# Keys and queries of local attention made two turns ahead on TensorE

## What was changed

TensorE's keys and queries become a function. Those of chunk c + 1 are issued behind the first of chunk c's three turns, thus two turns before that chunk's first turn, and ahead of the scores of chunk c - 1. Those of a unit's first chunk are issued behind the last `wo` of the lane's preceding unit, ahead of the wait for the eviction; those of a lane's very first chunk stand before its Gak matmuls. No other engine's program is changed, nor any wait of a bank.

```diff
+            def keys_queries(i, c):
+
+                if c == 0:
+                    e.wait_ge(*at(dve, "x", i))
                 Bk, Bq = self.cond2_ring(wk, 43 * i + 2 * c), self.cond2_ring(wk, 43 * i + 2 * c + 1)
...
                 self.cond2_ring_free(e, wk, i, 2 * c)
                 mm3(e, Bk[:], wk_, [x[:] for x in xr], True, True).then_inc(*inc(pe, "k", i, c))
                 self.cond2_ring_free(e, wk, i, 2 * c + 1)
                 mm3(e, Bq[:], wq, [x[:] for x in xr], True, True).then_inc(*inc(pe, "q", i, c))
-                yield
+            if i:
+                e.wait_ge(*at(a, "G", i - 1))
+            else:
+                keys_queries(0, 0)
+            for k, b in enumerate(un):
+                mm(e, Bs[96:112, k * 128:k * 128 + 128], self.Gak[:, b, :], self.X[:, b, :], k == 0, True)
+            for c in range(8):
+                yield
+                if c < 7:
+                    keys_queries(i, c + 1)
                 yield
                 if c:
                     scores(c - 1)
...
-            for c in (6, 7):
-                wo(c)
-                yield
+            wo(6)
+            yield
+            wo(7)
+            if i < 3:
+                keys_queries(i + 1, 0)
+            yield
             yield
```

## The program it belongs to

```python
q = (x @ WQ_w + WQ_b).reshape(Bx, Lx, nh, d)          # nh = 16 heads, d = 64
k = (x @ WK_w + WK_b).reshape(Bx, Lx, nh, d)
ak = (ax @ WK_w + WK_b).reshape(Bx, 1, nh, d)         # one key of the condition
av = (ax @ WV_w + WV_b).reshape(Bx, 1, nh, d)
pad_k = jnp.pad(k, ((0, 0), (1, 1), (0, 0), (0, 0)))
k_shift = jnp.stack([pad_k[:, t:Lx + t] for t in range(3)], axis=3)
K = jnp.concatenate([akb, k_shift], axis=3)           # 4 keys for each step
V = jnp.concatenate([avb, k_shift], axis=3)           # the values are the keys
scores = jnp.einsum('blhd,blhjd->blhj', q, K) / jnp.sqrt(jnp.float32(d))
alphas = jax.nn.softmax(scores, axis=-1)
att = jnp.einsum('blhj,blhjd->blhd', alphas, V).reshape(Bx, Lx, nh * d)
return att @ WO_w + WO_b
```

## Where the time went without the edit

| | before |
|---|---|
| time, median of 3 runs | 2283.95 us (2283.27 to 2293.73) |
| profiled execution, its own time | 2286.56 us |
| span of the profile | 2284.8 us |
| PE busy | 2012.3 us (88%) |
| DVE busy | 1706.1 us (75%) |
| ACT busy | 1007.3 us (44%) |
| POOL busy | 459.7 us (20%) |
| mean granted clock of TensorE | 0.944 |

### Its profile

How to read it: one execution, slowest core, us unless ns; L and a number is a source line. 1 busy time by engine, 2 the same in 40 slices (tenths; PEclk the granted TensorE clock), 3 DMA queues, 4 the chain that set the end, 5 groups by cost and what they waited for, 6 DMA issues and landing times.

```text
span 2284.8 us, 62451 instructions
## 1 busy us (share of the span) xinstructions
PE 2012.3 (88%) x25678; PEld 1278.4 (56%) x25755; DVE 1706.1 (75%) x3808; ACT 1007.3 (44%) x2835; POOL 459.7 (20%) x794
## 2 busy tenths in 40 slices
PE   7888889998887888787799999985999789999998
PEld 5555544444453343343567677763666456677776
DVE  3443489999955787777788888843989668888887
ACT  2333236666553121221455555542554445555554
POOL 2211000000000434235102122243332111212200
PEclk9999799999878999898899999997999999999999
DMA  2000000000010000000311111106554211111111
GB/s 61 4 3 4 2 1 1 1 1 1 1 38 15 0 1 1 1 1 0 103 51 48 40 48 44 39 3 127 107 103 78 65 39 40 43 44 44 44 57 37
DMA packets 76037, 76.60 MB, mean 34 GB/s; under 512 B 15756, under 2 KB 57060, under 8 KB 74180
## 3 DMA queue, kind: packets, MB, share of 16 engines
q1 hardware_dynamic: 71848, 70.11, 12.6%
q10 hardware_dynamic: 3904, 2.49, 0.4%
HBM read 60.09 MB, written 11.82 MB: 31 GB/s over the span
## 4 chain that ended last, share of the span: by engine, by line
PE 22%; DVE 19%; ACT 6%; issue 5%; DMA 1%; ACTq 1%; POOL 1%; SPq 1%; DVEq 0%; POOLq 0%
PE B L85 22%; DVE work L2108 4%; DVE hr L2072 3%; DVE work L2116 3%; DVE work L107 2%; ACT hr L103 2%; ACT ltc L103 2%; ACTq L2395 1%; ACT catt L103 1%; DVE lth L107 1%; DMA work<-work 1%; ACT work L103 1%; DVE lpq L107 1%; DVE lh L107 1%; DVE gr L1922 1%
## 5 line engine op out<-in xcount | busy, mean ns | idle before, releaser
L85 PE MATMUL B<-gr,wres 128*128 128x512 f32 x1248 | 353.1, 411 | 15.7 <-DVE work L2116 9.4
L103 ACT ACTIVATE work<-B 128x512 f32<-128x512 f32 (+7 forms) x468 | 240.2, 530 | 130.0 <-PE B L85 71.3
L85 PE MATMUL B<-work 128*128 128x128 bf16 (+3 forms) x1408 | 261.3, 313 | 27.8 <-DMA work<-work 7.5
L2158 POOL COPY G<-lh 128x32 f32<-128x32 f32 x256 | 148.2, 579 | 679.7 <-DVE lh L107 679.7
L85 PEld LDWEIGHTS B<-gr,wres 128*128 128x128 f32 x1248 | 214.4, 189 | 82.3 <-DVE work L2116 26.5
L103 ACT ACTIVATE hr<-work 128x512 fp32r<-128x512 f32 x272 | 173.0, 636 | 146.8 <-DVE work L2116 77.0
L85 PEld LDWEIGHTS B<-work 128*128 128x128 bf16 (+2 forms) x1408 | 141.5, 127 | 140.3 <-issue 80.6
L2072 DVE TENSOR_TENSOR hr<-work,hr 128x512 fp32r<-128x512 f32 x272 | 186.4, 685 | 8.1 <-ACT hr L103 6.6
L2108 DVE TENSOR_TENSOR work<-work 128x512 f32<-128x512 f32 x256 | 178.8, 698 | 14.7 <-ACT work L103 7.1
L107 DVE SCALAR_TENSOR_TENSOR work<-work,cw 128x512 f32<-128x512 f32 x240 | 179.1, 746 | 5.9
L85 PE MATMUL B<-hr,wres 128*128 128x512 f32 x624 | 178.0, 394 | 1.0 <-DVE hr L2072 1.0
(11 more groups left out here) (261 smaller groups left out, 3857.5 us busy)
## 6 DMA issues: line engine op xcount, KB each, us to landing
work<-wdr SPq DMA_DIRECT2D x128, 256.0 KB, 3.2
scr<-catt SPq DMA_DIRECT2D x144, 64.0 KB, 2.8
work<-scr SPq DMA_DIRECT2D x16, 384.0 KB
work<-scr SPq DMA_DIRECT2D x16, 192.0 KB
catt<-in_L_ffn_ew SPq DMA_DIRECT2D x24, 128.0 KB, 2.4
work<-scr SPq DMA_DIRECT2D x16, 128.0 KB
out<-work SPq DMA_DIRECT2D x32, 64.0 KB, 2.2
work<-in_x ACTq DMA_DIRECT2D x2, 512.0 KB, 5.3
```

Source lines behind the costliest of these rows:

```text
L85: return e.matmul(out, lhsT, rhs, start=start, stop=stop, skip_group_check=True)
L103: return e.activation(out, in_, func, bias=bias, scale=scale)
L2158: e.tensor_copy(self.G[:, :, t], self.lh[:, t % 4, :]).then_inc(*inc("l.pool", "h", li, t))
```

## Forecast, written ahead of the run

The bound was VectorE's idle time ahead of the query-key products, 36.2 us. Overlapped chunks 9 us plus turns between units 12 us, 21 us, less 2 us for the softmax, gave 2265 us, range 2252 to 2278 us.

## Measured

About level: a run takes 0.41% less time than it did.

| | before | after |
|---|---|---|
| median of 7 runs each | 2287.78 us (2283.27 to 2293.73) | 2277.97 us (2273.6 to 2286.49) |
| ratio | | 0.9959 (95% interval 0.9939 to 0.9979) |
| span of the profile | 2284.8 us | 2277.5 us |
| local attention, first `gr` split to VectorE's last own sum | 701.48 to 1092.47: 391.0 us | 700.81 to 1081.81: 381.0 us |

A forecast was written before the change was run, and what follows sets the result against it.

The forecast's parts named there:

- each overlapped chunk saves 0.2 us, 9 us in all: Local attention, overlapped turns: the 0.3 us gap before the first query-key product closes; 0.2 us for some 45 chunks, 9 us.
- the turns between units save 12 us: Six turns between units of the same lane: VectorE's waits for TensorE shrink by some 2 us each, 12 us in all.
- the softmax keeps about 2 us: Ahead of the query-key products: the other lane's softmax keeps part of VectorE's 36.2 us idle time; 2 us taken off.
- The strongest way to the other side: In 56 chunks early keys and queries delay a needed broadcast or scores, 0.3 us each: 2301 us; chance of slower 0.04.

## Review

### Why the prediction was right in direction and wrong in size

The forecast was 2265 us, 19 us below the 2283.95 us known then: 9 us from the chunks in which one lane's keys and queries meet the other lane's broadcasts, 12 us from the turns between two units, less 2 us for the softmax. Measured were 9.8 us less, 2287.78 to 2277.97 (ratio 0.9959, 0.9939 to 0.9979). That 2277.97 us still lies inside the stated range of 2252 to 2278 us is luck: further executions had moved the median of the kernel before up by 3.8 us.

**The main cause of what was measured.** Keys and queries made early took 27.0 us out of VectorE's waits ahead of the query-key products (46.1 to 19.1 us in the stage of local attention). But 20.6 us of waiting came back at two other places of the same queue: 12.6 us at VectorE's own attention sums, which wait for GpSimd, and 8.0 us at the products with broadcast weights. With 2.6 us less busy time and 1.0 us less waiting in the softmax the stage became 10.0 us shorter. For the larger return the cause was shown by taking it away: with a third buffer for the sums the wait for GpSimd fell from 20.7 to 5.0 us and the stage from 381.0 to 376.0 us. The 8.0 us are read from where the waits stand: 3.6 us in one lane's turns between units, where its early keys and queries are ahead of the other lane's broadcasts, and 4.4 us behind the softmaxes.

**The step "each overlapped chunk saves 0.2 us, 9 us in all" failed.** It saw rightly that the gap of 0.3 us would close and that TensorE needs about 4.0 us a chunk: VectorE's six products then took 3.77 us, TensorE's round 4.0 us. But the gap stood in 20 chunks and not in 45, 6.4 us in all, and the step left out the third engine. `wo` (TensorE's product with WO) frees the buffer that GpSimd sums into, two chunks deep; it now stands behind the next chunk's keys and queries, and VectorE waits for GpSimd's sum every fourth chunk. Between two such sums three gaps of 0.3 us became one wait of 1.56 us, and the four chunks took 17.94 us instead of 17.72. In all 6.4 us went and 12.6 us came: this part lost 6 us where 9 were forecast as gain, more than the whole miss. With the third buffer four chunks took 16.50 us in the changed order and 17.72 us in the old one, so the saving was there to be had, but not with two buffers.

**The step "the turns between units save 12 us" came out at 10.0 us, partly by luck.** The waits for keys and queries in the six turns fell from 22.2 to 8.5 us, and 3.6 us came back ahead of the other lane's broadcasts. The forecast had read one lane's turn (waits of 1.47, 1.89 and 1.53 us) and taken some 2 us of it for each of the six; the other lane's three turns have another shape, one wait of 2.4 to 2.6 us. It also needs the rest of the change: with only the unit's first keys and queries moved, the stage was 5.4 us shorter and the kernel's ratio 0.9989 (0.9978 to 1.0). The early keys and queries then stand right ahead of those of the other lane's last chunk, 3.30 us in a row, and VectorE waits 2.85 us for the latter. When the last chunk's are early too, this wait is 0.34 us.

**The step "the softmax keeps about 2 us" did not look at the clock.** By place the softmaxes kept nothing: waits for keys and queries behind one lane's softmaxes fell by 7.7 us, those for the first broadcasts rose by 4.4 us. But in a softmax TensorE has small pieces with waits between them, and the granted clock falls to 0.50 (1.2 GHz) after them in many, not all, of the eight. Before the change it was 0.50 or 0.54 at the end of two of the first lane's four softmaxes and 0.91 to 0.93 at the other two; after it was 1.00 at all four. Before, VectorE's two waits behind such a softmax were 2.79 + 2.49 us at the low clock and 1.25 + 1.36 us at the high one, 2.7 us apart; so by an estimate from these rows 5.3 of the 10.0 us go with the clock. The change puts 1.66 us of keys and queries between the softmax's transposes and the broadcasts; at 0.50 they took 2.93 us. With keys and queries early inside the units alone the clock was 0.50 to 0.70 at the end of all four of the first lane's softmaxes; VectorE waited 5.65, 3.98, 5.65 and 3.99 us there and the kernel was slower than before (2291.18 us, 1.0024). With eight unread matmuls added in each softmax the clock there was 1.00, the kernel took 2276.38 us (0.9956), and each of the four waits was 2.62 us. So in that kernel 18.7 us of the stage (398.6 to 379.9) hung on the clock, about half of it in each lane. In the changed kernel the first lane's softmaxes happened to stay at 1.00 and the second lane's did not; with the unread matmuls the second lane's four waits fell from 19.7 to 10.2 us, the stage from 381.0 to 371.7 us and the time to 2270.06 us (0.9922). Those waits had been 17.6 us before the change, so for the most part they are not its doing. The Trainium skill, "TensorE: Matmul & The Clock Gate", section "What's actually happening", says that the clock gate has two states, set by how busy the array has been recently; the rows agree, with 1.00 and 0.50 in the stretches and matmuls that take nearly twice as long in the lower one.

**The strongest way to the other side was the right mechanism, in a part of the change.** It said that keys and queries in a row on TensorE's queue would hold up something that VectorE needs sooner. They do hold up `wo` and the first broadcasts; inside the units alone that and the low clock outweighed the gain, and with the clock up they did not (1.0024 and 0.9956). In the whole change the turn between units paid more. The Trainium skill, "PSUM — Partial Sum Buffer", section "Engine vs sequencer instructions", says that matmuls start and complete in program order; the 3.30 us of keys and queries ahead of the waiting scores agree. With only the unit's first keys and queries moved, the products of these scores had ended at 819.11 and the scores ran at 822.96.

**What stays open.** The kernel before was not run with unread matmuls, so the change's own worth at a full clock is not measured. An estimate: with 5.3 us less behind the first lane's softmaxes and 7.5 us less in the second lane's waits (17.6 to 10.2) its stage would be 378.2 us against 371.7 in the changed kernel, a difference of 6.5 us. Why TensorE's clock stays up in the first lane's softmaxes of the changed kernel and not with the third buffer, which has the same order there, is not settled either.

### What to carry to other kernels

When the wait of a saturated queue is removed, look for the next wait of the same queue before counting the saving: add up its waits by place before and after, and follow each buffer ring one engine further (here TensorE, GpSimd, VectorE). Count in the trace how often a gap occurs before multiplying it (here 20 times, not 45). Time the parts of a change that moves work together and apart; here -5.4 and +7.6 us made -10.0, because the place of each decided what the other ran into and because the clock fell in one and not in the other. Where TensorE works in small pieces between waits, read the granted clock of just that stretch before explaining a delay by order.

### What the runs showed of the hardware that was not expected

Matmuls whose result nobody reads made a kernel faster: eight of them (fp32r, 128 x 512) in each of eight softmaxes brought the changed kernel from 0.9959 to 0.9922 of the time before, and the part inside the units from 1.0024 to 0.9956. The mean granted clock in the stage rose from 0.94 to 0.98 and from 0.90 to 0.97. The same order of TensorE's instructions ran one stretch at 1.00 in one kernel and at 0.50 in another, whose earlier turns were a little longer or shorter; and within the kernel before, the same softmax of a later unit ended at 0.92 and at 0.50.
